# Attention scores in 32-row strips of TensorE, with the maxima placed by DMA

### What does this kernel compute?

```python
def attn(x):                                   # x: (16, 512, 128)
    qkv = (x @ qkv_w + qkv_b).reshape(b, n, 3, 16, 8)
    q, k, v = jnp.moveaxis(qkv, 2, 0)
    a = jnp.einsum('bnhd,bmhd->bhnm', q, k) * 8 ** -0.5
    out = jnp.einsum('bhnm,bmhd->bnhd', softmax(a), v).reshape(b, n, c)
    return out @ proj_w + proj_b

def ffn(x):                                    # lin(x, w, s) = (x @ w.T) * s
    h = silu(lin(x, w1_w, w1_s)) * lin(x, w2_w, w2_s)
    h = gelu(lin(h, h1_w, h1_s))
    h = gelu(lin(h, h2_w, h2_s))
    return lin(h, w3_w, w3_s)

x = x + layernorm(attn(layernorm(x)))
x = x + layernorm(ffn(layernorm(x)))
```

### Which lines change?

Each head of a group gets a strip of 32 partitions in both `q_rows` and `k_rows`: 24 rows of the product, two rows for its maximum (a high and a low part). The zeros between heads, and their memsets, are gone; `k_rows` shrinks from 16 to 4 row blocks. A half quarter now issues two transposed score matmuls (strips 0 and 1, then 2 and 3) and two score matmuls of the other two strips, followed by two pieces of fill. One maximum instruction reads both score banks. ScalarE empties the turned maxima into a new tile `max_rows`, and SyncE moves them into the strips with four transfers per group; TensorE waits for these before a group's transposed scores. The queries too go in by four transfers per group instead of one. Maxima are turned at steps 10, 26, 43 and 58 instead of 11, 27, 43 and 59, and the order of SyncE's transfers in an iteration is another.

```diff
-QROWS = 3 * 4 * D
-MROWS = 8
+QROWS = 3 * D
+MROWS = 2
+STRIP = 32
-MAX_TURNED = {11: 1, 27: 2, 43: 3, 59: 4}
+MAX_TURNED = {10: 1, 26: 2, 43: 3, 58: 4}
-        k_rows = sb("k_rows", [P, H, N], F32R)
+        k_rows = sb("k_rows", [P, G, N], F32R)
+        max_rows = sb("max_rows", [4 * MROWS, 2, N], F32R)
+        def max_count(j, g):
+            return fill_count(j - 1, "max0", "act") if g == 0 else fill_count(j, f"max{g}", "act")
...
             def move_kq(j, g):
...
-                sp.dma_start(q_rows[0:QROWS, g, :].bitcast(F32), q_split[32 * g:32 * g + 32].bitcast(F32)).then_inc(kq_moved[g], 16)
                 for i in range(4):
                     h = 4 * g + i
-                    sp.dma_start(k_rows[24 * i:24 * i + 24, h, :].bitcast(F32), k_split[D * h:D * h + D].bitcast(F32)).then_inc(kq_moved[g], 16)
+                    strip = slice(STRIP * i, STRIP * i + QROWS)
+                    sp.dma_start(q_rows[strip, g, :].bitcast(F32), q_split[D * h:D * h + D].bitcast(F32)).then_inc(kq_moved[g], 16)
+                    sp.dma_start(k_rows[strip, g, :].bitcast(F32), k_split[D * h:D * h + D].bitcast(F32)).then_inc(kq_moved[g], 16)
+            def move_max(j, g):
...
+                wait_apart(sp, (emptied["act"], max_count(j, g)))
+                for i in range(4):
+                    rows = slice(STRIP * i + QROWS, STRIP * i + QROWS + MROWS)
+                    sp.dma_start(q_rows[rows, g, :].bitcast(F32),
+                                 max_rows[MROWS * i:MROWS * i + MROWS, g % 2, :].bitcast(F32)).then_inc(max_moved[g], 16)
...
             def body(b):
                 move_kq(b, 3)
                 move_o(b - 1, 3)
+                move_max(b, 1)
+                move_max(b, 2)
...
                 move_kq(b + 1, 0)
                 move_o(b, 0)
-                for g in (1, 2):
-                    move_kq(b + 1, g)
-                    move_o(b, g)
+                move_o(b, 1)
+                move_kq(b + 1, 1)
+                move_max(b, 3)
+                move_kq(b + 1, 2)
+                move_o(b, 2)
+                move_max(b + 1, 0)
...
             def transposed_scores(b, t, i):
...
                 if kt == 0 and i == 0:
-                    at = (b - 1, "max0") if g == 0 else (b, f"max{g}")
-                    wait(pe, emptied["act"], fill_count(*at, "act"))
+                    wait(pe, max_moved[g], 64 * (b + 1))
                 u = 4 * t + i
                 wait(pe, exp_done, n + 1 - {53: 2, 54: 4, 55: 2, 56: 4}.get(u, 3))
-                nc.tensor.matmul(sT_ps[:, sT_bank(u), :], k_rows[0:QROWS + MROWS, h, P * kt:P * kt + P],
-                                 q_rows[0:QROWS + MROWS, g, :], start=True, stop=True).then_inc(sT_done, 1)
+                strip = slice(STRIP * i, STRIP * i + QROWS + MROWS)
+                nc.tensor.matmul(sT_ps[:, sT_bank(u), :], k_rows[strip, g, P * kt:P * kt + P], q_rows[strip, g, :],
+                                 start=True, stop=True).then_inc(sT_done, 1)
-            def scores(b, t, i):
+            def scores(b, t, half):
...
-                wait(pe, max_done, 64 * j + 16 * g + 4 * qt + i - 1)
-                nc.tensor.matmul(s_ps[:, i % 2, :], q_rows[0:QROWS, g, P * qt:P * qt + P],
-                                 k_rows[0:QROWS, 4 * g + i, :], start=True, stop=True).then_inc(s_done, 1)
+                wait(pe, max_done, 32 * j + 8 * g + 2 * qt + half)
+                for c in (0, 1):
+                    i = 2 - 2 * half + c
+                    strip = slice(STRIP * i, STRIP * i + QROWS)
+                    last = nc.tensor.matmul(s_ps[:, c, :], q_rows[strip, g, P * qt:P * qt + P], k_rows[strip, g, :],
+                                            start=True, stop=True)
+                last.then_inc(s_done, 1)
...
             def body(b):
                 for t in range(QUARTERS):
-                    for i in range(4):
+                    for half in (0, 1):
                         if valid(b):
-                            transposed_scores(b, t, i)
-                        scores(b, t, i)
-                        fill(b, 4 * t + i)
+                            transposed_scores(b, t, 2 * half)
+                            transposed_scores(b, t, 2 * half + 1)
+                        scores(b, t, half)
+                        fill(b, 4 * t + 2 * half)
+                        fill(b, 4 * t + 2 * half + 1)
                     outputs(b - 1 if t == 0 else b, (t - 1) % QUARTERS)
...
             def empty_maxima(b, g):
-                empty(b, f"max{g}", q_rows[QROWS:QROWS + MROWS, g, :], rows=MROWS)
+                j = b + g // 4
+                wait(act, max_moved[(g - 2) % 4], 64 * (j + g % 4 // 2))
+                empty(b, f"max{g % 4}", max_rows[:, g % 2, :], rows=4 * MROWS)
...
-            def maximum(b, t, i):
+            def maximum(b, t, half):
...
-                nc.vector.reduce_max(maxes[:, g % 2, qt, i:i + 1], s_ps[:, i % 2, :], AX.X).then_inc(max_done, 1)
+                nc.vector.reduce_max(maxes[:, g % 2, qt, i:i + 2], s_ps[:], AX.X).then_inc(max_done, 1)
```

More of the change, by code:

```diff
@@ L156, in build @@
         maxes = sb("maxes", [P, 2, NT, 4])
-        max_split = sb("max_split", [P, 2, NT, MROWS])
+        max_split = sb("max_split", [P, 2, NT, 4, MROWS])
         o_group = sb("o_group", [P, N])
@@ L184, in build @@
         zeros_dve = sem("zeros_dve")
-        zeros_pool = sem("zeros_pool")
         wT_turned = sem("wT_turned")
@@ L192, in build @@
         kq_moved = [sem(f"kq_moved{g}") for g in range(G)]
+        max_moved = [sem(f"max_moved{g}") for g in range(G)]
         o_moved = sem("o_moved")
@@ L300, in _ @@
             sp.wait_ge(consts_pool, 5)
-            sp.wait_ge(zeros_dve, 1)
-            sp.wait_ge(zeros_pool, 1)
             for i in range(4):
-                for row in (QROWS + i, QROWS + 4 + i):
-                    sp.dma_start(k_rows[row:row + 1].rearrange("p (g i) n -> p g i n", i=4)[:, :, i, :].bitcast(F32),
-                                 ones_row).then_inc(ones_placed, 16)
+                for row in range(STRIP * i + QROWS, STRIP * i + QROWS + MROWS):
+                    sp.dma_start(k_rows[row:row + 1, :, :].bitcast(F32), ones_row).then_inc(ones_placed, 16)
             def move_kq(j, g):
@@ L312, in move_kq @@
                 wait_apart(sp, (k_split_done, j + 1), (sT_done, (j - 1) * 64 + 16 * g + 16))
-                sp.dma_start(q_rows[0:QROWS, g, :].bitcast(F32), q_split[32 * g:32 * g + 32].bitcast(F32)).then_inc(kq_moved[g], 16)
                 for i in range(4):
                     h = 4 * g + i
-                    sp.dma_start(k_rows[24 * i:24 * i + 24, h, :].bitcast(F32), k_split[D * h:D * h + D].bitcast(F32)).then_inc(kq_moved[g], 16)
+                    strip = slice(STRIP * i, STRIP * i + QROWS)
+                    sp.dma_start(q_rows[strip, g, :].bitcast(F32), q_split[D * h:D * h + D].bitcast(F32)).then_inc(kq_moved[g], 16)
+                    sp.dma_start(k_rows[strip, g, :].bitcast(F32), k_split[D * h:D * h + D].bitcast(F32)).then_inc(kq_moved[g], 16)
+            def move_max(j, g):
+                if not valid(j):
+                    return
+                wait_apart(sp, (emptied["act"], max_count(j, g)))
[3 more added lines that the diff above has]
+                                 max_rows[MROWS * i:MROWS * i + MROWS, g % 2, :].bitcast(F32)).then_inc(max_moved[g], 16)
             def move_o(j, g):
@@ L402, in fill @@
                     turn_weights(u - WEIGHT_STEP, list(turned_weights())[u - WEIGHT_STEP][0])
-                if isinstance(b, int) and b == 0 and u == 59:
+                if isinstance(b, int) and b == 0 and u == 58:
                     pe.wait_ge(w_lo, TURNED + 1)
@@ L421, in fill @@
                         for k in range(NT):
-                            last = nc.tensor.transpose(bank[0:MROWS, P * k:P * k + P], max_split[:, g % 2, k, :], ident[:])
+                            last = nc.tensor.transpose(bank[0:4 * MROWS, P * k:P * k + P],
+                                                       max_split[:, g % 2, k, :, :].rearrange("p i m -> p (i m)"), ident[:])
                         last.then_inc(fill_done, 1)
@@ L467, in transposed_scores @@
             def transposed_scores(b, t, i):
-                g, kt, h, n = t // 4, t % 4, t // 4 * 4 + i, 64 * b + 4 * t + i
-                if isinstance(b, int) and b == 0 and n == 0:
+                g, kt, n = t // 4, t % 4, 64 * b + 4 * t + i
+                if isinstance(b, int) and b == 0 and t == 0 and i == 0:
                     pe.wait_ge(ones_placed, 16 * 8)
-                    pe.wait_ge(zeros_dve, 2)
+                    pe.wait_ge(zeros_dve, 1)
                 if kt == 0 and i == 0:
-                    at = (b - 1, "max0") if g == 0 else (b, f"max{g}")
-                    wait(pe, emptied["act"], fill_count(*at, "act"))
+                    wait(pe, max_moved[g], 64 * (b + 1))
                 u = 4 * t + i
```

(53 more changed lines are left out.)

### What does the profiler show before the change?

The page is one execution under the profiler, slowest core; times in us unless marked ns, Lnnn a source line. Parts: engine busy times, 40 slices in busy tenths (PEclk is TensorE's granted clock), DMA queues, the critical chain, the costliest instruction groups (busy, mean ns, idle before and its releaser), DMA issues. The chain is left out here.

```text
span 1621.5 us, 24905 instructions
## 1 busy us (share of the span) xinstructions
PE 1471.1 (91%) x7100; PEld 910.5 (56%) x7100; DVE 1212.0 (75%) x2491; ACT 1021.5 (63%) x1642; POOL 479.0 (30%) x618
## 2 busy tenths in 40 slices
PE   3988999999999999999999999999999999998865
PEld 2444655665656566565656655565665656564543
DVE  4888778787878778687877868787787878777332
ACT  0545667676676767666666756667676666767432
POOL 3102223233333323333332323333232333312223
PEclk9999999999999999999999999999999999999977
DMA  5011102111110211111021111102111110100000
GB/s 132 17 37 31 35 20 43 23 40 24 35 29 19 49 23 39 25 38 21 19 49 23 39 23 35 26 19 49 23 39 26 41 25 24 34 15 20 14 1 13
DMA packets 52322, 50.06 MB, mean 31 GB/s; under 512 B 8720, under 2 KB 34704, under 8 KB 52272
## 3 DMA queue, kind: packets, MB, share of 16 engines
q1 hardware_dynamic: 52272, 49.45, 14.1%
HBM read 11.61 MB, written 4.19 MB: 10 GB/s over the span
## 5 line engine op out<-in xcount | busy, mean ns | idle before, releaser
L764 DVE TENSOR_REDUCE maxes<-s_ps 128x1 f32<-128x512 f32 x1024 | 693.4, 683 | 288.8 <-PE s_ps L489 285.1
L604 ACT ACTIVATE probs<-sT_ps 128x512 f32<-128x512 f32 x1024 | 592.7, 599 | 369.6 <-PE sT_ps L479 354.3
L479 PE MATMUL sT_ps<-q_rows,k_rows 104*128 104x512 f32 x1024 | 442.4, 432 | 13.5 <-ACT probs L604 13.5
L489 PE MATMUL s_ps<-k_rows,q_rows 96*128 96x512 f32 x1024 | 423.0, 415 | 21.5 <-DVE maxes L764 15.0
L479 PEld LDWEIGHTS sT_ps<-q_rows,k_rows 104*128 104x128 f32 x1024 | 195.5, 191 | 274.5 <-issue 164.0
L381 PE MATMUL fill_ps<-hid_a,h1T 128*128 128x512 f32 x768 | 240.5, 412 | 44.4 <-DVE hid_a L650 38.3
L501 PE MATMUL o_ps<-probs,v_cols 128*16 128x512 f32 x2048 | 277.1, 614 | 0.3
L381 PE MATMUL fill_ps<-hid_a,h2T 128*128 128x512 f32 x768 | 248.6, 406 | 6.3 <-ACT pre L524 4.7
L489 PEld LDWEIGHTS s_ps<-k_rows,q_rows 96*128 96x128 f32 x1024 | 199.1, 195 | 85.6 <-DVE maxes L764 50.5
L381 PEld LDWEIGHTS fill_ps<-hid_a,h1T 128*128 128x128 f32 x768 | 148.4, 197 | 85.8 <-DVE hid_a L650 44.6
L381 PEld LDWEIGHTS fill_ps<-hid_a,h2T 128*128 128x128 f32 x768 | 141.9, 190 | 39.1 <-ACT pre L524 7.3
(11 more groups left out here) (96 smaller groups left out, 1514.2 us busy)
## 6 DMA issues: line engine op xcount, KB each, us to landing
q_rows<-q_split SPq DMA_DIRECT2D x64, 192.0 KB
k_rows<-k_split SPq DMA_DIRECT2D x256, 48.0 KB
o_chan<-o_group SPq DMA_DIRECT2D x256, 32.0 KB
x_in<-in_L_attn_x SPq DMA_DIRECT2D x16, 256.0 KB, 2.7
x_res<-in_L_attn_x SPq DMA_DIRECT2D x16, 256.0 KB, 2.7
out_x<-y_out SPq DMA_DIRECT2D x16, 256.0 KB, 2.7
gated<-in_L_ffn_h_w SPq DMA_DIRECT2D x1, 1024.0 KB, 8.4
acts<-in_L_ffn_h_w SPq DMA_DIRECT2D x1, 1024.0 KB, 10.5
```

Source lines behind the costliest of these rows:

```text
L479: nc.tensor.matmul(sT_ps[:, sT_bank(u), :], k_rows[0:QROWS + MROWS, h, P * kt:P * kt + P], q_rows[0:QROWS + MROWS, g, :], start=True, stop ...
L489: nc.tensor.matmul(s_ps[:, i % 2, :], q_rows[0:QROWS, g, P * qt:P * qt + P], k_rows[0:QROWS, 4 * g + i, :], start=True, stop=True).then_in ...
L604: nc.scalar.activation(probs[:, t % 2, i, :], sT_ps[:, sT_bank(u), :], ACT.Exp, scale=SCALE).then_inc(exp_done, 1)
L764: nc.vector.reduce_max(maxes[:, g % 2, qt, i:i + 1], s_ps[:, i % 2, :], AX.X).then_inc(max_done, 1)
```

### What were the times without the change?

| | |
|---|---|
| median of 3 runs | 1632.28 us (1631.87 to 1632.47) |
| span of the profiled execution, first to last instruction | 1621.5 us (a run's own time is listed only for the three runs above) |
| TensorE busy | 1471.1 us (91%) |
| TensorE weight loads, which overlap it | 910.5 us (56%) |
| VectorE busy | 1212.0 us (75%) |
| ScalarE busy | 1021.5 us (63%) |
| GpSimd busy | 479.0 us (30%) |
| DMA queue, share of 16 engines' span | 14.1% |
| mean granted TensorE clock | 0.976 of full speed |

### Faster or slower?

Change in run time: -3.2%.

The kernel became faster, but by far less than forecast: 1574.62 us (median of 4 runs, 1570.43 to 1583.80) against 1632.38 us, a ratio of 0.9675 with a 95% interval from 0.9641 to 0.971. That is 57.8 us, where 142 us were forecast; the time itself lies inside the stated range (1395 to 1600 us).

A forecast was written before the change was run, and what follows sets the result against it. The prediction took TensorE to bound the steady part, with all engines in lockstep. From 1632 us it took 275 us for overlapping score matmuls and added 130 us of losses, giving about 1490 us, range 1395 to 1600.

The forecast's parts named there:

- the sum: Whole kernel: 1632 - 275 + 130 gives about 1490 us.
- the saving of TensorE: Score matmuls of both kinds: 512 groups of four save 0.44 to 0.64 us each, likeliest about 275 us.
- three give-backs: Losses set against the gain: pairs waiting perhaps 50 us, late maxima 30 us, lower clock perhaps 50 us.
- the first statement: Steady part: TensorE bounds the kernel, busy 1471 of 1621 us, VectorE 1212, ScalarE 1022.
- The size of the overlap: Score matmuls on four row strips: a group of four takes 0.3 to 0.5 us, not 0.94.
- VectorE's saving: Maxima on VectorE: half of 1024 instructions go, same elements read; some 50 us less work.
- The wait of a pair for the whole pair's maximum: Score pairs: they wait for the whole pair's maximum, with no second bank to run ahead; perhaps 50 us lost.
- The transfers of the maxima: Maxima moved to their strips by four more issues per group: 0.5 us late, 64 times, 30 us lost.
- The clock: TensorE after waits: idle time costs clock, and more waits cost perhaps 50 us.

### Why the forecast had the direction and not the size

**The main cause of the gain** is that four score matmuls on four strips run side by side. With the new program unchanged but for matmuls of all 128 rows, which ran one after the other (four in 0.93 us), the kernel took 1632.0 us, the time of before within the interval of the ratio (0.9986 to 1.0018); with strips it takes 1574.6 us. The 57 us are the overlap, net of the half clock that came with it; the merged maxima, the new order and the transfers cancel among themselves.

**The step that failed** is the sum: it took the saving of TensorE, put at 275 us, at full value as time, and subtracted 130 us for three give-backs. It rested on the first statement, that TensorE bounds the kernel because it is busy 1471 of 1621 us. The forecast itself said that the engines run in lockstep and that none has much room, but the sum had no term for this. TensorE does not bound the kernel alone. Halving the columns of the score matmuls in the old program took about 235 us from TensorE and brought 84 us. Halving the columns of the maxima there took 265 us from VectorE and brought 87 us; in the new program the same cut took 272 us and brought 93 us. So a cut of this size is worth about a third on either engine (ScalarE was not tried). Of some 210 us that the strips took away, 57 us, about a quarter, came out.

Where the rest went is shown in part. Score matmuls' weight loads waited 217 us for exponentials and maxima instead of 116 us, in all; these are upper bounds of TensorE's idle time. And the clock fell, with the strips (0.92) as with the halved columns (0.935, beside 0.971 of the kernel before), so TensorE's third is what is left after half clock took some back. In the 13 middle iterations the new program with matmuls of all 128 rows took 1204.9 us at a mean clock of 0.99, and with strips 1149.0 us at 0.95, that is some 24 and some 115 us at half clock. Half of these 91 us more, 45 us, is TensorE work lost, by an estimate, where about 170 of the 210 us were saved and 56 us came out as time. The clock is then a part of the shortfall and not the whole; a run that parts it from the waits was not made.

**The size of the overlap** was right in kind and too large: four matmuls were put at 0.3 to 0.5 us, saving 0.54 on average. They do cost 0.43 us, but each change between strips and full-row matmuls costs about 0.1 us more, ahead of the strips and behind them. The three full-row matmuls (all 128 rows) between two groups of strips here take 0.89 us, where three in a row take 0.70:

```profile
707.27 0.50 PE L502 MATMUL s_ps<-k_rows,q_rows 24*128 24x512 f32 x2
707.70 0.96 PE L391 MATMUL fill_ps<-hid_a,h2T 128*128 128x512 f32 x3
708.59 0.50 PE L488 MATMUL sT_ps<-q_rows,k_rows 26*128 26x512 f32 x2
```

Every other time strips follow the output product. There nothing is lost ahead of them, and in the kernel before the first score matmul behind that product cost 0.34 us instead of 0.235:

```profile
712.22 0.50 PE L479 MATMUL sT_ps<-q_rows,k_rows 104*128 104x512 f32 x1
712.56 0.40 PE L489 MATMUL s_ps<-k_rows,q_rows 96*128 96x512 f32 x1
```

So the groups save 0.94 - 0.43 - 0.2 = 0.31 us and 1.04 - 0.43 - 0.1 = 0.51 us in turn, 0.41 us on average; 512 x 0.41 is about 210 us, an estimate.

The Trainium skill (TensorE: Matmul & The Clock Gate, "The mechanism") says that a weight load overlaps a running matmul only when their row groups differ. That alone does not explain the 0.1 us: a full-row weight load shares its rows with the full-row matmul before it, and in this trace such loads of 0.19 us start under running matmuls that stand 0.23 us apart. Ahead of strips (at 704.84 us) the first weight load starts 0.36 us after the end of the load before it; why is not shown. Its table "Measured speedup vs the span model" has 3.07 times for four row strips; here it is 0.94 / 0.43 = 2.2 times, without the changes, and the measurement decides.

**VectorE's saving** was forecast at 50 us and was 66 us (1212.0 to 1145.6), mainly since a maximum over a pair takes 1.217 us and two took 1.366 us.

**The wait of a pair for the whole pair's maximum**, put at 50 us, shows as no net loss: without the overlap the regrouped program runs its middle iterations 1 us faster than the old one (92.7 against 93.8 us), pairs, transfers and all. But it is not free: in that run weight loads waited 95.5 us for maxima instead of 50.5 us, and the lighter maxima seem to pay for it.

```profile
PEld s_ps L505 <- DVE maxes L789: 95.5, 134, 2.0
```

**The transfers of the maxima**, put at 30 us, cost TensorE next to nothing by direct waits. The trace of the new kernel has 1.1 us of idle TensorE behind them in all (5.5 us of its weight loads):

```profile
L488 PE MATMUL sT_ps<-q_rows,k_rows 26*128 26x512 f32 x1024 | 292.7, 529 | 26.8 <-ACT probs L624 25.6 <-DMA q_rows<-max_rows 1.1
```

**The clock**, put at 50 us, was tied to idle time. At two levels, 1.2 and 2.4 GHz, a mean granted clock of 0.976 over 1621.5 us is 78 us at the lower one; 0.92 over 1568.6 us is 251 us. (Twice the missing share is the share of half clock.) Half clock does follow idle time: in the new kernel, after a wait of 1.56 us for VectorE, strips took 0.79 us instead of 0.50. But in the first two iterations the clock fell to 0.73 with TensorE busy 156 of 173 us, where the kernel before had 0.99 with 145 of 159 us. With full rows in these two iterations alone the clock there was 0.96, the two took the same 173 us, and the kernel took 1575.3 us, as with strips: in that stretch the low clock cost no time that the overlap did not bring, or something other than TensorE set its length. So the clock's term left out the shape of the matmuls as a cause. What half clock costs in the middle iterations was not separated; with 235 us taken from TensorE in the old program the clock fell there too, to 0.94.

**Left open**: the first two iterations are 13 us longer in the new program than in the old one even at a clock of 0.96 and without overlap. The trace shows the queue of transfers held longer: the new kernel's transfers of maxima for groups 1 and 2 sit in it from 67.3 us, and the next sequence's keys and the first outputs follow only from 88.3 and 94.2 us, where the old one issued them at 79.3 and 82.9 us (4 us of the difference is the later start of the iterations). That this is the cause was not tried.

### What carries over to other kernels?

A busy share of 91% does not make an engine the bound when engines go through short steps together: halve the work of one engine in a trial run and read what its time is worth (here about a third) before summing its savings. That is the worth of the whole cut and no fixed rate: once the maxima of the old kernel were halved, TensorE was busy 1132 of 1157 us in the middle, and there it did bound. Row strips of 32 do run side by side, and pay most where several strip matmuls stand together and few switches to full-row work lie between.

### What did the runs show of the hardware?

- TensorE ran mostly at half clock while its records showed hardly any idle time: 117.9 of 120 us busy at a granted clock of 0.62, when the first two iterations had an extra full-row matmul ahead of each transposed score matmul of 26 rows. With full rows in every score matmul and no extra ones, and 145.9 of 172.7 us busy in the first two iterations, it was 0.96. The Trainium skill (TensorE: Matmul & The Clock Gate, "What's actually happening") says that the gate follows how busy the engine has been; these two rows show that the busy share of the profile does not tell it.
- Four matmuls on four strips of 32 rows cost 0.43 us together, where four in a row cost 0.94; each change between full-row matmuls and strips costs about 0.1 us (0.89 us instead of 0.70 for three full-row matmuls with strips on both sides).
- A full-row matmul among strips parts them: at half clock, transposed score matmul and full-row matmul in turn start 0.72 us apart (in the run with the extra matmuls).
- Each maximum of 512 columns carries a fixed part: 2 x 0.683 - 1.217 = 0.149 us went when two became one.
- A transfer of two rows of 2 KB keeps the issuing queue about 0.6 us; four of them took 2.48 us, and four of 24 rows 2.87 us.
